# One reduction over both maxima banks, and the maxima's matmuls ahead of the scores

## What was changed

VectorE's two reductions of a slot become one over both banks, 1024 columns, ahead of the chain's step. For this the two banks become one tensor `ps2`, with `ps[0]` and `ps[1]` as views of it, and the semaphores of the two banks become one pair, `max_filled` and `max_done`. On TensorE the maxima of a slot are issued ahead of the scores of that slot.

```diff
-        ps = [pb(f"ps{i}", [128, 512]) for i in range(2)]
+        ps2 = pb("ps2", [128, 2, 512])
+        ps = [ps2[:, i, :] for i in range(2)]
...
                 if u:
-                    pe.wait_ge(s("max0_done"), u)
-                    pe.wait_ge(s("max1_done"), u)
+                    pe.wait_ge(s("max_done"), u)
                 for i in range(2):
                     for e in range(2):
                         ins = mm(ps[e][:, L * i:L * i + L], qs[64 * e:64 * e + KS, b % 3, 2 * g + i, 128 * lt:128 * lt + 128],
                                  ks[64 * e:64 * e + KS, b % 3, 2 * g + i, :], start=True, stop=True)
-                        if i == 1:
-                            ins.then_inc(s(f"max{e}_filled"), 1)
+                ins.then_inc(s("max_filled"), 1)
...
             def turn_a(t):
                 for n in range(NS):
+                    if real(t + 1):
+                        maxima(t + 1, n)
                     if real(t):
                         scores(t, n)
-                    if real(t + 1):
-                        maxima(t + 1, n)
                     chain(chain_steps(t, n))
...
-            def maximum(b, n, e):
+            def maximum(b, n):
                 g, lt = divmod(n, LT)
-                dve.wait_ge(s(f"max{e}_filled"), NS * b + n + 1)
+                dve.wait_ge(s("max_filled"), NS * b + n + 1)
                 if b and n % (NS // 2) == 0:
                     dve.wait_ge(s("shift_ready"), 2 * (b - 1) + n // (NS // 2) + 1)
-                nc.vector.tensor_reduce(nm[:, lt, e, 2 * g:2 * g + 2], ps[e][:, :].rearrange("p (h l) -> p h l", h=2),
-                                        AX.X, ALU.max, negate=True).then_inc(s(f"max{e}_done"), 1)
+                nc.vector.tensor_reduce(nm[:, lt, :, 2 * g:2 * g + 2], ps2[:, :, :].rearrange("p e (h l) -> p e h l", h=2),
+                                        AX.X, ALU.max, negate=True).then_inc(s("max_done"), 1)
...
                     if real(t + 1):
-                        maximum(t + 1, n, 0)
+                        maximum(t + 1, n)
                     chain(chain_steps(t, n))
-                    if real(t + 1):
-                        maximum(t + 1, n, 1)
```

More of the change, by code:

```diff
@@ L189, in cond_seq_program @@
                   6: pst[1][:, 2:4, :].rearrange("p a l -> p (a l)"), 7: m7}
-        up_bank = [pst[0][:, 0:2, :].rearrange("p a l -> p (a l)"), pst[0][:, 2:4, :].rearrange("p a l -> p (a l)"), ps[0][:, :], ps[1][:, :]]
+        up_bank = [pst[0][:, 0:2, :].rearrange("p a l -> p (a l)"), pst[0][:, 2:4, :].rearrange("p a l -> p (a l)"), ps[0], ps[1]]
         st_bank = [pst[0][:, 2 * i:2 * i + 2, :].rearrange("p a l -> p (a l)") for i in range(2)]
@@ L692, in _ @@
             pe.wait_ge(s("exp_done"), NS * B)
-            for i in range(2):
-                pe.wait_ge(s(f"max{i}_done"), NS * B)
+            pe.wait_ge(s("max_done"), NS * B)
             up_projection(0, 0)
@@ L951, in rotated_basis @@
                 dve.sem_inc(s("fq_ready"), 1)
-            def maximum(b, n, e):
+            def maximum(b, n):
                 g, lt = divmod(n, LT)
-                dve.wait_ge(s(f"max{e}_filled"), NS * b + n + 1)
+                dve.wait_ge(s("max_filled"), NS * b + n + 1)
                 if b and n % (NS // 2) == 0:
                     dve.wait_ge(s("shift_ready"), 2 * (b - 1) + n // (NS // 2) + 1)
-                nc.vector.tensor_reduce(nm[:, lt, e, 2 * g:2 * g + 2], ps[e][:, :].rearrange("p (h l) -> p h l", h=2),
-                                        AX.X, ALU.max, negate=True).then_inc(s(f"max{e}_done"), 1)
+                nc.vector.tensor_reduce(nm[:, lt, :, 2 * g:2 * g + 2], ps2[:, :, :].rearrange("p e (h l) -> p e h l", h=2),
+                                        AX.X, ALU.max, negate=True).then_inc(s("max_done"), 1)
             def shift(b, hf):
-                for e in range(2):
-                    dve.wait_ge(s(f"max{e}_done"), NS * b + 4 * hf + 4)
+                dve.wait_ge(s("max_done"), NS * b + 4 * hf + 4)
                 if b:
@@ L1529, in shift @@
             def shift(b, hf):
-                for e in range(2):
-                    pool.wait_ge(s(f"max{e}_done"), NS * b + 4 * hf + 4)
+                pool.wait_ge(s("max_done"), NS * b + 4 * hf + 4)
                 await_fill(pool, f"nmT{hf}", b - 1)
```

## The program it belongs to

```python
ada = silu(c) @ W_ada + b_ada
h = modulate(layernorm(x), shift_msa, scale_msa)
qkv = h @ W_qkv + b_qkv
scores = einsum('blhd,bmhd->bhlm', q * scale, k)
o = einsum('bhlm,bmhd->blhd', softmax(scores), v)
x = x + gate_msa * (o @ W_proj + b_proj)
x = x + gate_mlp * mlp(modulate(layernorm(x), shift_mlp, scale_mlp))
```

```python
U, _ = qr(P)
R = expm(A)            # A skew, 64 x 64 per sequence
z = einsum('btn,nd->btd', x, U)
out = x + einsum('btd,nd->btn', z @ R - z, U)
```

## Baseline

| | us |
|---|---|
| median of 3 runs | 371.62 |
| lowest and highest run | 369.65, 375.18 |
| the profiled execution | 374.48 |
| its span, first to last instruction | 372.6 |

### One profiled run, no edit

The page is one execution under the profiler, slowest core; times in us unless marked ns, Lnnn a source line. Parts: engine busy times, 40 slices in busy tenths (PEclk is TensorE's granted clock), DMA queues, the critical chain, the costliest instruction groups (busy, mean ns, idle before and its releaser), DMA issues.

```text
span 372.6 us, 7520 instructions
## 1 busy us (share of the span) xinstructions
PE 293.7 (79%) x2613; PEld 175.5 (47%) x2613; DVE 244.6 (66%) x778; ACT 139.5 (37%) x254; POOL 120.9 (32%) x309
## 2 busy tenths in 40 slices
PE   2888966887977868797889787989767988978764
PEld 1333522444434444463545544655445565657553
DVE  6857567667768768859889888863344554544443
ACT  2111112487575545435555455555212141200000
POOL 5812803305208284225262242324555100100000
PEclk9999999999999898979999999999998999956555
DMA  4833321221622312302212100000000000000004
GB/s 117 266 84 106 84 65 24 53 79 43 199 43 55 93 39 51 82 18 60 74 48 58 42 3 4 3 3 2 1 3 0 0 2 1 2 0 0 2 1 127
DMA packets 20285, 17.99 MB, mean 48 GB/s; under 512 B 3541, under 2 KB 18087, under 8 KB 20122
## 3 DMA queue, kind: packets, MB, share of 16 engines
q1 hardware_dynamic: 19638, 16.38, 16.5%
q10 hardware_dynamic: 610, 1.14, 1.0%
HBM read 12.32 MB, written 4.81 MB: 46 GB/s over the span
## 4 chain that ended last, share of the span: by engine, by line
PE 46%; DVE 34%; issue 7%; SPq 4%; ACT 3%; POOL 1%; DMA 0%; DVEq 0%; ACTq 0%; POOLq 0%
DVE nm L959 13%; PE m L666 7%; PE m L495 4%; PE ps L455 4%; PE pst L269 4%; PE m L291 4%; DVE gp L766 4%; PE pst L386 3%; DVE gm L767 2%; PE m L275 2%; PE pst L648 2%; PE pst L270 2%; PE ps L648 2%; SPq L259 2%; PE pst L476 2%
## 5 line engine op out<-in xcount | busy, mean ns | idle before, releaser
L959 DVE TENSOR_REDUCE nm<-ps 128x2 f32<-128x512 f32 x128 | 87.7, 689 | 35.1 <-PE ps L455 31.6
L1197 ACT ACTIVATE pex<-pst 128x1024 f32<-128x1024 f32 x64 | 65.6, 1025 | 39.3 <-PE pst L476 38.3
L455 PE MATMUL ps<-ks,qs 54*128 54x256 bf16 x256 | 28.3, 300 | 28.2 <-DVE nm L959 27.9
L796 DVE TENSOR_SCALAR pm<-m 64x1 f32<-64x1 f32 x64 | 13.6, 213 | 40.6 <-PE m L291 40.0
L495 PE MATMUL m<-pex,ve 128*32 128x256 f32 x512 | 37.4, 413 | 0.0
L1541 POOL TENSOR_TENSOR xin<-xin,res 128x288 f32<-128x288 f32 x16 | 12.7, 792 | 60.6 <-DVE res L989 60.6
L291 PE MATMUL m<-qst,ident 64*64 64x64 f32 (+42 forms) x128 | 20.5, 239 | 15.0 <-DVE qst L802 15.0
L455 PEld LDWEIGHTS ps<-ks,qs 54*128 54x128 bf16 x256 | 10.6, 99 | 42.0 <-issue 36.2
L275 PE MATMUL m<-gm,ident 64*64 64x65 f32 x126 | 24.0, 278 | 7.0 <-DVE gm L767 4.0
L476 PE MATMUL pst<-qs,ks 56*128 56x256 bf16 x256 | 26.5, 286 | 2.8 <-DMA qs<-nmT 1.8
L291 PEld LDWEIGHTS m<-qst,ident 64*64 64x64 f32 x128 | 13.3, 146 | 29.3 <-DVE qst L802 21.5
(11 more groups left out here) (270 smaller groups left out, 574.7 us busy)
## 6 DMA issues: line engine op xcount, KB each, us to landing
scr_qk<-parts SPq DMA_DIRECT2D x24, 144.0 KB, 2.0
qs<-scr_qk SPq DMA_DIRECT2D x96, 36.0 KB
ks<-scr_qk SPq DMA_DIRECT2D x72, 36.0 KB
gates<-scr_ada SPq DMA_DIRECT2D x2, 576.0 KB, 6.0
out_dram<-xin SPq DMA_DIRECT2D x8, 144.0 KB, 2.0
wr<-in_L_cond_W_dram SPq DMA_DIRECT2D x1, 1134.0 KB
xin<-in_x_dram SPq DMA_DIRECT2D x1, 864.0 KB, 5.0
ks<-scr_qk ACTq DMA_DIRECT2D x24, 36.0 KB
```

The lines of the kernel that those rows point to most:

```text
L455: ins = mm(ps[e][:, L * i:L * i + L], qs[64 * e:64 * e + KS, b % 3, 2 * g + i, 128 * lt:128 * lt + 128], ks[64 * e:64 * e + KS, b % 3, 2 * ...
L959: nc.vector.tensor_reduce(nm[:, lt, e, 2 * g:2 * g + 2], ps[e][:, :].rearrange("p (h l) -> p h l", h=2), AX.X, ALU.max, negate=True).then_ ...
L1197: nc.scalar.activation(pex[:, n % 4, :, :], pst[0][:, :, :], ACT.Exp, scale=ATT_SCALE).then_inc(s("exp_done"), 1)
```

## Timing with the edit

Change in run time: -3.9%.

The changed kernel takes 360.01 us (median of four runs, 356.82 to 363.23); the kernel before, run beside it, 371.54 (369.65 to 375.18). The ratio is 0.961, with a 95% interval of 0.948 to 0.973. The profiled execution shown here is the shortest, 356.82 with a span of 354.7, and that of before, 374.48 with 372.6, was one of its longer ones. Their difference, 17.7, is therefore larger than the 14.6 that the ratio gives (371.5 x 0.0394) and the 11.5 between the medians.

The account below looks back on a forecast made before the run. TensorE and VectorE were taken to wait on each other over the same two banks. Slot gains of 14.30 us less 1.56 and 1.06 gave 11.7; off 374.48 or the median 371.62, that forecast 360.0 us, range 353.4 to 368.0.

Parts of the forecast that it names:

- The mechanism: Reduction slots: banks free before the elimination, so the fill lies beside it; period is the larger of TensorE's and VectorE's time.
- The price of the wide reduction: VectorE's 1024-column reduction taken at 1.22 us, between 1.21 and 1.38, saving 0.16 us a slot by itself.
- The SP step: Turn 2 from slot 1: SP queue's 20.3 us from first DMA to turn 3's scores stays untouched, gaining nothing.
- The deduction for slot 5 of turns 3 to 6: Scores move behind the maxima and ScalarE's eviction with them: 4 x 0.39, 1.56 us off the gain.
- second collisions: POOL's long subtraction could hit the elimination twice in shorter slots: up to 1.25 us more in each of turns -1 to 4.
- The 1.3 and 1.7: Sign in the profile after: turns 4 and 5 about 1.3 and 1.7 us shorter.
- The 1.06: Slot 4 of turn 1, 3.56 to 2.50 us: counted as not gained since ScalarE is busy 3.50 of 3.56.
- (1 falls): Rival: wide reduction costs two (1.38 us) or elimination meets POOL twice; 364.2 to 367.9 us; chance 0.20.
- (2): Rival: with fewer waits TensorE's clock may hold, up to 4 us more gained; 353.4 to 356.5; chance 0.10.
- (3): Rival: scores up to 0.39 us later hold up the exponential; slower, up to 381.7 us; chance 0.06.
- (4): Rival: the unsplit reduction delays the elimination's result by 0.53 us, costing 6.4 in 12 slots; 366.3 us; chance 0.04.
- (5): Rival: TensorE seldom back from extras when max_done comes, early release worth nothing; 371.6 us; chance 0.03.

Follow-up runs that it names:

- e3: The new order on TensorE with both old 512-column reductions ahead of the elimination, against the kernel before; 361.36 us, ratio 0.969.
- e4: The whole change but with the one 1024-column reduction behind the elimination, against the kernel before; 387.28 us, ratio 1.036.
- e11: The whole change run a third time, unaltered, against the kernel before; 359.89 us, ratio 0.957.
- e1: The wide reduction ahead of the elimination with TensorE's old order (scores, then maxima), against the kernel before; 359.95 us, ratio 0.965.
- e9: Whole change plus upper-row DMAs behind nmT's, 16 each in turns 1 and 2, mask behind turn 3's shift, MLP weights in turn 6; 355.29 us, 0.956 against before.
- e2: The kernel before with only the maxima moved ahead of the scores, two reductions around the elimination kept; 380.5 us, ratio 1.012.
- e12: e9 with TensorE's old order (scores, then maxima), ratio against the kernel before; 354.52 us, ratio 0.953.

## Looking back

### Why the prediction was right

**The mechanism held.** The fill lies beside the elimination, the elimination behind one reduction doesn't hold TensorE back, and slots end at the busier engine's time. In turn 4 slot 0 was forecast at 2.26 and slot 3 at 2.78; they took 2.26 and 2.77. e3 has the early release without the wide instruction and keeps most of the gain; e4 has the wide instruction without the early release and is slower than before.

**The price of the wide reduction** was taken at 1.22 us between 1.21 and 1.38; it is 1.22. ScalarE's two-bank row was the right neighbour.

**The SP step** held exactly: 20.33 us from SP's first DMA to the scores of turn 3, with a longer wait of TensorE ahead of them (3.33, before 1.79), and 20.31 in e11 (109.96 to 130.27). The length of turn 2 is no test of it: its gain, 0.82 (forecast 0.34), would be 3.29 by e11, with the wait in turn 3 instead. What I hadn't seen is that the start of turn 2 stands behind the same queue: its scores at 106.10 follow a nmT DMA of 1.76 that landed at 106.06, issued behind the first 8 DMAs of the upper rows.

**The size** was a little small, and that the median of 360.01 lies on the forecast of 360.0 is luck. The sum was 11.7; the medians give 11.5, the ratio 14.6 (with an interval that takes in 11.7), the two loops 18.2. Three terms make 6.2 of the 6.5 by which the loops exceed it:

- The deduction for slot 5 of turns 3 to 6, -1.56, measured +2.1 (1.43, 0.47, 0.13, 0.06): 3.7 off. In turns 3 and 4 the eviction of the shared bank comes behind ScalarE's copies of the projection. With the old order (e1, turn 4) these waited 0.37 for TensorE after the exponential; a later exponential only fills that gap, so the later scores cost nothing there (3.51 against 3.50). In turn 5 they do cost 0.44, which the gain of the earlier release just outweighs; in turn 6 they don't (2.87, in e1 2.86). Some 1.0 of the 1.43 in turn 3 is the clock: the slot took 4.93 before, that of turn 4, at 2.4 GHz, 3.97.
- Slot 7 of turn -1 gained 1.82 (5.08 to 3.26) where 0.28 was forecast: 1.5 off. I priced second collisions with GpSimd as a loss; here the two that there were before got shorter. The timelines of VectorE and GpSimd in that slot:

```profile
59.08 1.22 DVE L957 TENSOR_REDUCE nm<-ps 128x4 f32<-128x1024 f32 x1 [1.48 <-PE ps L455]
...
60.41 0.91 DVE L764 SCALAR_TENSOR_TENSOR gp<-gm,gp,below 64x1 f32<-64x1 f32 x1
...
61.66 0.55 DVE L966 CAST nmb<-nm 128x16 bf16<-128x16 f32 x1
```

```profile
59.67 1.64 POOL L1514 TENSOR_TENSOR qkr<-qk,parts 96x768 f32<-96x768 f32 x1 [13.03 <-ACT parts L1170]
61.37 0.82 POOL L1518 CAST parts<-qkr 96x768 bf16<-96x768 f32 x1
```

  The reduction runs through the first part of GpSimd's instruction unharmed, so the elimination meets only what is left of it: 0.91 and 0.55 here, against 1.52 and 1.48 in the same slot before.
- The last reduction has no period after it, and I left it out. Its slot went from 2.22 to 1.23: 1.0 off.

The rest cancels, as it happens. Its largest parts: in turn 2 slot 0 lost 0.82 with the wait for nmT, and slots 1 and 2 lost 1.73 at the lower clock; slot 0 of turn 3 lost 2.23 with the next such wait; slot 4 of turn 2 and slot 6 of turn 3, which had the lower clock before, gained 3.39. The 1.3 and 1.7 named as signs for turns 4 and 5 leave out the deduction for slot 5; by the sum they are 0.9 and 1.3, and 1.91 and 1.79 were measured.

The 1.06 that I didn't count in slot 4 of turn 1 was rightly left out for the most part: 3.56 became 3.34.

**The rivals.** The reduction doesn't cost two, and the collisions shrank (1 falls): of lines 764 and 966 (before, 766 and 969), 7 instructions of the loop took over 0.5 us before, 9.98 in all, and 8 after, 8.13. The clock didn't hold longer (2): the lower level lasted 13.6 us of the loop in both traces, 126.0 to 129.4, 139.7 to 143.1 and 156.7 to 163.6 before, 107.7 to 114.5 and 128.2 to 135.0 after; it only moved to other slots. That fewer waits hold it isn't shown either: in the loop of e9, without the waits of turns 2 and 3, the lower level lasted 6.8 us (61.5 to 68.4), but it did so too in that of e11, the whole change with those waits (128.9 to 135.8). The scores' place (3) was seen to cost in slot 5 alone: 0.44 in one slot beside the merge, 0.72 and 0.66 in two with the order alone (e2). The split (4) is no better (e3), and the change does what it says (5).

**Open:** whether the order on TensorE is worth anything beside the merge, some 1% at most; whether the queue edits of e9 and e12 gain in time and not only in the loop of one trace; and what moves the clock, in the order-alone kernels too.

### What to carry to other kernels

When two engines hand a buffer back and forth, look at what stands on the consumer's queue between its last read of the buffer and the read before it: moving that work behind the last read lets the refill lie beside it, and here that was worth some 4%, while the same instruction on the wrong side of that work cost 3.6%. Work out each slot as the larger of the engines' busy times, and keep out the slots that a queue or a third engine ends; the neighbour for an unmeasured width is the nearest row that crosses the same border. Once the pair is freed, look at the in-order DMA queue: taking its wait out of two turns made the loop some 6 us shorter in the traces, which the times don't yet show clear of noise, once the work that was put off stood where nothing waited behind it.

### What the runs showed of the hardware

A reduction over two PSUM banks took 1190 to 1226 ns in the 64 instructions, median 1224, also beside GpSimd's long instructions. The second 512 columns cost 535 ns over the first's 689, about the 546 of the prediction's 1.07 ns a column, so no fee shows for the bank border.

The VectorE instruction of line 764 took 0.21 us in most slots and 2.15 at most. In slot 7 of turn -1 it started at 60.41 within GpSimd's subtraction and ended at 61.32, when that one ended (59.67 + 1.64 = 61.31); the cast of line 966 ended at 62.21, GpSimd's cast at 62.19. Both ended with GpSimd's instruction; whether they ran slowly or were held until then isn't shown. By the Trainium skill, "SBUF — State Buffer", section "Who interferes with whom", a VectorE instruction with two SBUF inputs contends with GpSimd's reads, casts can, and a reduction on trn2 never does; the trace agrees on all three: 0.91 us for line 764, 0.55 for the cast, 1.22 for the reduction beside the same subtraction.
